# State space block: loads, bias, sums, matrices and residuals rearranged

**Trace summary.** How to read it: one execution, slowest core, us unless ns; L and a number is a source line. 1 busy time by engine, 2 the same in 40 slices (tenths; PEclk the granted TensorE clock), 3 DMA queues, 4 the chain that set the end, 5 groups by cost and what they waited for, 6 DMA issues and landing times. The chain is left out here.

```text
span 1124.4 us, 26105 instructions
## 1 busy us (share of the span) xinstructions
PE 952.0 (85%) x8765; PEld 614.2 (55%) x8765; DVE 822.1 (73%) x2063; ACT 700.1 (62%) x1459; POOL 471.8 (42%) x539
## 2 busy tenths in 40 slices
PE   4675799999999999998787899994966768999994
PEld 2342333334343333343455687784755557999991
DVE  5888989999999999986676555555696874644444
ACT  3696277778788877776465566673702656666660
POOL 5807222223322111222557745562403176776442
PEclk9886599999999999997888999996978767999996
DMA  7235202111111100001211322547266233332216
GB/s 212 80 111 190 100 30 74 42 40 40 47 50 51 47 31 30 3 9 32 60 61 53 92 80 74 169 124 250 62 160 171 57 104 93 83 105 76 63 56 232
DMA packets 102426, 96.85 MB, mean 86 GB/s; under 512 B 15181, under 2 KB 85672, under 8 KB 102296
## 3 DMA queue, kind: packets, MB, share of 16 engines
q1 hardware_dynamic: 88048, 75.13, 23.1%
q0 software_dynamic: 8640, 17.84, 4.6%
q10 hardware_dynamic: 5608, 2.21, 0.7%
HBM read 60.05 MB, written 34.82 MB: 84 GB/s over the span
## 5 line engine op out<-in xcount | busy, mean ns | idle before, releaser
L598 DVE TENSOR_REDUCE part<-sps 128x2 f32<-128x1024 f32 (+2 forms) x307 | 327.4, 1113 | 25.4 <-PE sps L586 15.8
L1150 ACT ACTIVATE prob<-tpa 128x1024 f32<-128x1024 f32 (+1 forms) x208 | 192.8, 927 | 51.4 <-PE tpa L1096 49.4
L945 POOL TENSOR_SCALAR_AFFINE_SELECT prob<-prob 128x512 f32<-128x512 f32 x128 | 81.2, 647 | 319.3 <-ACT prob L1150 319.3
L2066 POOL DMA_INDIRECT yk<-yo,place x142 | 145.0, 1021 | 106.6 <-ACT yo L2095 86.2
L1116 PE MATMUL ops<-prob,vs 128*32 128x512 f32 (+3 forms) x1536 | 160.9, 507 | 0.3 <-POOL prob L945 0.3
L692 POOL DMA_INDIRECT xg<-pair,slot x128 | 126.0, 984 | 79.8 <-DVE slot L1677 41.7
L1150 ACT ACTIVATE prob<-tpb 128x512 f32<-128x512 f32 (+1 forms) x224 | 126.8, 566 | 40.7 <-PE tpb L1096 40.7
L579 PE MATMUL sps<-pair 48*128 48x512 bf16 (+2 forms) x734 | 132.6, 338 | 10.1 <-DVE part L598 7.8
L2185 PE MATMUL banks<-xT,y 128*128 128x128 f32 x852 | 109.0, 279 | 1.4 <-ACT xT L2075 0.6
L2123 DVE COPY place<-xt 128x1 uint32<-128x1 uint32 x142 | 21.6, 152 | 117.1 <-ACT esg L2089 77.7
L2185 PEld LDWEIGHTS banks<-xT,y 128*128 128x128 f32 x852 | 102.9, 195 | 2.4 <-issue 1.4
(11 more groups left out here) (421 smaller groups left out, 1874.8 us busy)
## 6 DMA issues: line engine op xcount, KB each, us to landing
xt<-xg SPq DMA_DIRECT2D x142, 65.0 KB
qk<-term SPq DMA_DIRECT2D x24, 256.0 KB, 2.6
pair<-qk SPq DMA_DIRECT2D x64, 96.0 KB
arena<-kpad SPq DMA_DIRECT2D x6, 1024.0 KB, 12.4
powers<-powr SPq DMA_DIRECT2D x8, 516.0 KB, 5.7
pair<-powers SPq DMA_DIRECT2D x8, 516.0 KB, 4.6
pair<-qk SPq DMA_DIRECT2D x64, 64.0 KB
pair<-yk SPq DMA_DIRECT2D x8, 512.0 KB, 6.9
```

The source lines that it names most:

```text
L598: return nc.vector.tensor_reduce(to, src, AX.X, ALU.max, negate=True)
L945: nc.gpsimd.affine_select(out=blk, in_=blk, pattern=[[0, HQ], [1, P]], compare_op=ALU.is_ge, fill=0.0, base=0, channel_multiplier=-1).then ...
L1150: nc.scalar.activation(prob[:, at:at + len(units), 0:n], slot_of(t, m)[:, :, 0:n], ACT.Exp, scale=float(HD) ** -0.5).then_inc(exp_done, 1)
L2066: nc.gpsimd.indirect_dma_start(out=d.yk, out_offset=bass.IndirectOffsetOnAxis(ap=place[:, u:u + 1], axis=0), in_=yo[u][:], in_offset=None) ...
```

**Timings so far.**

- time, median of 3 runs: 1122.77 us (1121.54 to 1124.97)
- profiled execution: its time, its span: 1125.85 us, 1124.4 us
- busy over the span: PE 85%, DVE 73%, ACT 62%, POOL 42%
- last scatter of layer 0 issued (GpSimd): 764.11 us
- first output load issued, last one: 766.55, 770.11 us
- block of the state space layer starts working: 771.0 us
- last copy of projected rows starts (ScalarE): 810.60 us, 1.03 us long
- states start (TensorE): 811.73 us
- fifth and sixth matrix issued: 817.45 us
- TensorE waits for matrices 5, 6, 7, 8 until: 823.6, 828.3, 831.9, 835.3 us
- last coefficient of the states written (VectorE): 842.4 us
- next block's first work: 858.85 us
- granted TensorE clock, 762 to 771, 771 to 785, 785 to 800 us: 0.73, 0.62, 0.95
- the same, 820 to 838, 838 to 860 us: 0.71, 0.89

**Task.**

```python
x = x + gb * _L0_ffn_ref(h, ...)                 # two expert outputs per token, weighted, and a shared expert
h = _layernorm(x) * (1 + ca) + sa
x = x + ga * _L1_attn_ref(h, ...)

def _L1_attn_ref(x, in_W, in_b, log_dt, C, log_A_real, A_imag, D_skip, glu_W, glu_b, out_W, out_b):
    x_in = x @ in_W.T + in_b
    u = jnp.swapaxes(x_in, 1, 2)
    ...
    K = jnp.exp(dtA[:, :, None] * jnp.arange(Lseq))          # Lseq = 128, 32 states per channel
    k = 2.0 * jnp.einsum('hn,hnl->hl', Ceff, K).real
    y = irfft(rfft(u, n) * rfft(k, n), n)[..., :Lseq]        # a causal convolution within 128 tokens
    y = y + u * D_skip[:, None]                              # (x comes in with length 1024)
    y = gelu(y, approximate=False)
    z = jnp.einsum('oh,bhl->bol', glu_W, y) + glu_b[None, :, None]
    a, g = jnp.split(z, 2, axis=1)
    y = swapaxes(a * sigmoid(g), 1, 2)
    return y @ out_W.T + out_b + x
```

**Patch.** The loads of the expert outputs move from the end of the block before to the start of the state space block, with the wait for the last scatters. The bias of the input projection, so far an fp32 product of the identity with the bias, becomes one bf16 product: VectorE splits the bias into three bf16 pieces that lie in three rows, and a matrix of ones adds them. TensorE adds the two expert outputs of half batches 6 and 7 in two banks of PSUM. Twelve of the 16 turns come first and the other four behind the first transposes. The fifth matrix gets a buffer of its own and is loaded after six half batches are summed; the other three follow behind the states. Gelu has four result buffers, it had two. GpSimd's residuals are gone: VectorE does half batches 0 to 2 ahead of the recurrence and 3 to 7 behind it.

```diff
--- before.py
+++ after.py
@@ -2312,13 +2312,28 @@
         gs = slice(n * GI, (n + 1) * GI)
         sp.dma_start(w.powr4[:, :, gs, :], d.powers[:, :, gs, :]).then_inc(w.p_in, 16)
 
-    def combine(dve, s):
+    outputs_summed = sem("outputs_summed")
+    SUMMED = (6, 7)
+    halves = lambda s: gat[s].rearrange("p (j k c) -> p k j c", k=2, c=C)
+
+    def add_outputs(pe, s, out):
+        pe.wait_ge(got[s], 16)
+        for k in range(2):
+            ins = nc.tensor.matmul(out.rearrange("p (j c) -> p j c", j=4), w.ident[:], halves(s)[:, k], start=k == 0, stop=k == 1)
+        ins.then_inc(outputs_summed, 1)
+
+    def combine(dve, s, both=None):
         v = nc.vector
         dve.wait_ge(got[s], 16)
         pair = gat[s].rearrange("p (j k c) -> p j k c", k=2, c=C)
         a0, a1 = pair[:, :, 0, :], pair[:, :, 1, :]
-        link(v.tensor_tensor(a0, a0, a1, ALU.add))
-        link(v.tensor_tensor(a0, a0, w.gate[:, 1, s // 2:s // 2 + 1, :].to_broadcast([P, 4, C]), ALU.mult))
+        src = a0
+        if s in SUMMED:
+            dve.wait_ge(outputs_summed, s - SUMMED[0] + 1)
+            src = both.rearrange("p (j c) -> p j c", j=4)
+        else:
+            link(v.tensor_tensor(a0, a0, a1, ALU.add))
+        link(v.tensor_tensor(a0, src, w.gate[:, 1, s // 2:s // 2 + 1, :].to_broadcast([P, 4, C]), ALU.mult))
         xs = w.x[:, 4 * s:4 * s + 4, :]
         v.tensor_tensor(xs, xs, a0, ALU.add).then_inc(x_done, 1)
 
@@ -2328,7 +2343,7 @@
 
     made = Work()
     made.load, made.combine, made.statistics, made.x_done, made.var_done = load, combine, statistics, x_done, var_done
-    made.powers = powers
+    made.powers, made.add_outputs, made.summed = powers, add_outputs, SUMMED
     return made
 
 
@@ -2349,13 +2364,11 @@
             def _(sp):
                 routed.sync(sp)
                 experts.sync(sp)
-                for u in range(UN):
-                    sp.wait_ge(w.y_out[layer][u], 16 * len(range(u, NTILE, UN)))
                 if layer == 0:
                     sp.wait_ge(experts.sh_added, NB)
-                    for s in range(2 * NB):
-                        w.first.load(sp, s)
                 else:
+                    for u in range(UN):
+                        sp.wait_ge(w.y_out[layer][u], 16 * len(range(u, NTILE, UN)))
                     combined.sync(sp)
 
             @block.gpsimd
@@ -2708,17 +2721,24 @@
         matrix = lambda x, at: x[:, at:at + CI * P].rearrange("p (c l) -> p c l", l=P)
         flat, vflat = arena[:].rearrange("p a x -> p (a x)"), vr[:].rearrange("p n a g l -> p (n a g l)")
         low = [matrix(flat, u * CI * P) for u in range(4)]
-        tz = low + [matrix(vflat, (2 + u) * CI * P) for u in range(2)] + low[0:2]
+        tz = low + [matrix(w.room, 0)] + [matrix(vflat, (2 + u) * CI * P) for u in range(2)] + low[0:1]
         qc = vflat[:, 0:4 * NG * NT].rearrange("p (k g t) -> p k g t", k=4, g=NG)
         hflat = h_all[:].rearrange("p t g a b -> p (t g a b)")
         hT = [hflat[:, u * ST:(u + 1) * ST] for u in range(2)]
-        yl = [x.rearrange("p (g l) -> p g l", g=GI) for x in (q.rearrange("p k g a b -> p (k g a b)"), y_odd)]
+        late = [flat[:, CI * P + u * ST:CI * P + (u + 1) * ST] for u in range(2)]
+        yl = [x.rearrange("p (g l) -> p g l", g=GI) for x in (q.rearrange("p k g a b -> p (k g a b)"), y_odd, *late)]
+        sflat = s_all[:].rearrange("p t g a b -> p (t g a b)")
+        rest = [sflat[:, u * C:(u + 1) * C] for u in range(2)]
+        piece = [sflat[:, (2 + u) * C:(3 + u) * C].bitcast(BF16)[:, 0:C] for u in range(3)]
+        inb_rows = sb("inb_rows", [P, C], BF16)
 
         i_step, r_step = sem("i_step"), sem("r_step4")
-        EARLY, ON_POOL = 2, 4
+        EARLY = 3
         pool_normed, last_normed = sem("pool_normed"), sem("last_normed")
-        modr_set, x_added = sem("modr_set"), sem("x_added")
-        TURNED = [0, 7, 9, 12, 2 * NI]
+        modr_set = sem("modr_set")
+        TURNED = [0, 12, 2 * NI, 2 * NI, 2 * NI]
+        turn_bank = lambda k: bank[:, 4 + (k % 4 if k < NI else k % 2), :]
+        sum_bank = lambda s: bank[:, s, :]
         tr_done, hT_done, u_ps, u_out = (sem("str_done"), sem("shT_done"), sem("u_ps"), sem("u_out"))
         s_ps, s_out, hc_done = sem("s_ps4"), sem("s_out4"), sem("hc_done")
         root_done = sem("c_root")
@@ -2726,7 +2746,8 @@
         shifted, norm_done, turn_ps, turn_out = sem("shifted4"), sem("norm4"), sem("turn_ps"), sem("turn_out")
         tz_in = [sem(f"tz_in{n}") for n in range(NI)]
         t_ps, y_ps, y_out = sem("t_ps"), sem("y_ps"), sem("y_out4")
-        y_st = [sem(f"y_st{u}") for u in range(2)]
+        y_st = [sem(f"y_st{u}") for u in range(4)]
+        b_step, inb_set = sem("b_step"), sem("inb_set")
         with nc.Block(no_gpsimd_drain=True) as block:
             @block.sync
             def _(sp):
@@ -2734,20 +2755,25 @@
                     src = bass.AP(d.kpad.tensor, n * (CI * 2 * P) + 1, [[1, P], [2 * P, CI], [1, P]])
                     sp.dma_start(tz[n], src).then_inc(tz_in[n], 16)
 
+                for u in range(UN):
+                    sp.wait_ge(w.y_out[0][u], 16 * len(range(u, NTILE, UN)))
+                for s in range(2 * NB):
+                    w.first.load(sp, s)
                 for n in range(4):
                     matrix_in(n)
+                sp.wait_ge(x_done, 6)
+                matrix_in(4)
                 sp.wait_ge(s_ps, NI)
-                for n in (4, 5):
+                for n in (5, 6):
                     matrix_in(n)
-                for n in (6, 7):
-                    sp.wait_ge(t_ps, n - 5)
-                    matrix_in(n)
+                sp.wait_ge(t_ps, 1)
+                matrix_in(7)
                 for n in range(NI):
                     sp.wait_ge(y_out, n + 1)
                     dst = bass.AP(d.yt.tensor, n * (CI * TOK), [[P, P], [CG * TOK, GI], [1, P]])
-                    sp.dma_start(dst, yl[n % 2]).then_inc(y_st[n % 2], 16)
-                for u in range(2):
-                    sp.wait_ge(y_st[u], 16 * (NI // 2))
+                    sp.dma_start(dst, yl[n % 4]).then_inc(y_st[n % 4], 16)
+                for u in range(4):
+                    sp.wait_ge(y_st[u], 16 * (NI // 4))
 
             @block.vector
             def _(dve):
@@ -2781,15 +2807,25 @@
                     v.transpose(dst, src).then_inc(s_out, 1)
 
 
+                b_link = Chain(dve, b_step)
+                b_link(v.tensor_copy(piece[0], inb[:]))
+                b_link(v.tensor_tensor(rest[0], inb[:], piece[0], ALU.subtract))
+                b_link(v.tensor_copy(piece[1], rest[0]))
+                v.tensor_tensor(rest[1], rest[0], piece[1], ALU.subtract)
+                b_link(v.tensor_scalar(piece[2], piece[1], m.ident[:, 1:2], None, ALU.mult))
+                b_link(v.scalar_tensor_tensor(out=piece[2], in0=piece[0], scalar=m.ident[:, 0:1], in1=piece[2], op0=ALU.mult, op1=ALU.add))
+                v.scalar_tensor_tensor(out=inb_rows[:], in0=rest[1], scalar=m.ident[:, 2:3], in1=piece[2], op0=ALU.mult,
+                                       op1=ALU.add).then_inc(inb_set, 1)
+
                 combine(dve, 0)
                 combine(dve, 1)
                 statistics(dve, 0)
                 for b in range(NB):
                     if b + 1 < NB:
-                        combine(dve, 2 * b + 2)
+                        combine(dve, 2 * b + 2, sum_bank(6))
                     shifts(b)
                     if b + 1 < NB:
-                        combine(dve, 2 * b + 3)
+                        combine(dve, 2 * b + 3, sum_bank(7))
                         statistics(dve, b + 1)
                 dve.wait_ge(shifted, NB)
                 for t in range((NB - 1) * TPB, NB * TPB):
@@ -2799,6 +2835,9 @@
                 link(v.tensor_tensor(w.moda[:, 0], w.moda[:, 0], m.outb[:].rearrange("p (o c) -> p o c", o=1).to_broadcast([P, NB, C]), ALU.add))
                 v.tensor_tensor(w.moda[:, 0], w.moda[:, 0], w.gate[:, 2], ALU.mult)
                 v.tensor_tensor(w.moda[:, 1], w.moda[:, 1], w.gate[:, 2], ALU.mult).then_inc(modr_set, 1)
+                for s in range(EARLY):
+                    residual(s)
+                    into_x(s)
                 for n in range(NI):
                     states_out(n)
                 dve.wait_ge(s_out, NI)
@@ -2817,6 +2856,7 @@
 
 
                 PIECE = NG // 4
+                dve.wait_ge(t_ps, 5)
                 for k in range(4):
                     gs = slice(k * PIECE, (k + 1) * PIECE)
                     hr, hi = (h_all[:, :, gs, a, :].rearrange("p t g b -> p g b t") for a in range(2))
@@ -2829,7 +2869,7 @@
                     v.tensor_tensor(h_c[:, gs, 0, :], qc[:, 0, gs], qc[:, 1, gs], ALU.subtract)
                     v.scalar_tensor_tensor(out=h_c[:, gs, 1, :], in0=qc[:, 2, gs], scalar=-1.0, in1=qc[:, 3, gs], op0=ALU.mult,
                                            op1=ALU.subtract).then_inc(hc_done, 1)
-                for s in range(ON_POOL, 2 * NB):
```

(33 more changed lines are left out.)

**Forecast.** No engine alone bounds the state space block (764 to 859 us); front, middle and end gains let the next block start near 851 instead of 858.85, 7.9 us saved: 1122.8 to 1114.8 us, range 1110.5 to 1119.5.

**Outcome.** The edit hardly moved the run time (-0.47%).

| | before | after |
|---|---|---|
| time, median of 20 runs each | 1125.31 us (1120.60 to 1131.89) | 1119.03 us (1113.99 to 1127.18) |
| ratio of after to before | | 0.9953, 95% interval 0.9937 to 0.9969 |
| profiled execution: its time, its span | 1125.85, 1124.4 us | 1120.95, 1119.6 us |

The ratio is a gain of 5.3 us of 1125.3, between 3.5 and 7.1 us: faster by half a percent, and two thirds of the 7.9 us forecast. (The two medians alone differ by 6.3 us; the text goes by the ratio.) The single runs of one kernel spread over 11 to 13 us, so the block itself is read from the traces, as a stretch from the start of the last scatter of layer 0 (the last write of its expert outputs to DRAM, by GpSimd) to the next block's first IOTA. It was 764.11 to 858.87 us, 94.8 us. After the change it is 763.58 to 852.48 us, 88.9 us: 5.9 us shorter. There is one trace of each kernel.

A forecast was written before the change was run, and what follows sets the result against it.

The forecast's parts named there:

- The front: Block start to recurrence: states start some 3.7 us earlier, the recurrence gains about 3.3 us over 818.28.
- two more copies ahead of the second root: Front: with 2 us of sums on TensorE, these copies eat part of the gain; no size of their own given.
- three residuals ahead of the recurrence: End of the front: 6.2 us at 0.69 us an operation, holding VectorE a little before the recurrence.
- its earlier start: Start of the front: VectorE's first sum still waits for its load, issued no earlier, and gains about 1 us.
- the two adds taken from it: Front: two adds of 0.69 us each leave VectorE.
- The middle: Recurrence to state products: three matrices behind the states instead of four; products start near 830.6 instead of 837.15, 6.5 us gained.
- The end: Products take 16.4 us; Gelu waits for no store, which lands near 850; VectorE ends at 850.2, next block near 851.
- The feared case: Block end: 1.64 us not from GpSimd; 16 VectorE operations end at 865, about 7 us late, 1129 us; slower overall 0.04.
- The bias: Front, TensorE: each 1.02 us pair of bias records shrinks to about a quarter, 0.7 us saved on each of four blocks.

**Why the prediction was right in direction and half too large.**

Measured: 1125.3 us before, 1119.0 us after, ratio 0.9953, a gain of 5.3 us (3.5 to 7.1); 1114.8 us was forecast from a time before of 1122.8, a gain of 7.9 us, half as much again as came. In the traces the state space block, from the last scatter of layer 0 to the next block's first work, went from 94.8 to 88.9 us.

**The main cause of the gain is the fifth matrix, together with VectorE's shorter end.** Two paths end the block: the state products with the last Gelu and its store, and VectorE with its residuals. Before, the stores ended it at 94.8 us behind the last scatter, and VectorE stood at 93.2. After, VectorE ended it at 88.9, its own work done at 88.6. Neither path alone could have given the 5.9 us.

On the stores' path four transfers of 1 MB stood one behind the other between the states and the state products; now three do. With the fifth matrix again issued behind the states and all else as changed, the state products started 3.3 us later and the block took 92.2 us instead of 88.9. That is 3.3 of the 5.9 us, the largest single part, of which 1.2 us went with products that ran at a lower granted clock (0.74 against 0.92 over their first 8 us). The time ratio was 0.9977 (0.9949 to 1.0005) against 0.9953 (0.9937 to 0.9969), a gain of 2.6 us instead of 5.3; the intervals overlap, so the times point the same way but do not settle it.

On VectorE's path the time from its last coefficient to its end fell from 14.9 to 11.0 us, though it holds five residuals there instead of four, since none of its operations runs beside GpSimd any more; the first three residuals are done ahead of the recurrence. With the residuals of half batches 0 to 3 given back to GpSimd the block was 1.5 us longer, with the fp32 bias 1.0 us, with the sums on VectorE no longer (88.8 against 88.9 us). Moving the loads alone, in the kernel before, shortened the block by 2.0 us, of which 0.8 us is in the front. The parts interact, so these figures need not add up to 5.9. The four result buffers of Gelu were not undone by themselves; before, its last waited 2.66 us for a store, after the change none did.

**The front, up to the start of the recurrence, was the step that failed.** The forecast had the states start 3.7 us earlier and the recurrence 3.3 us earlier. It took "two more copies ahead of the second root" as a small loss, and three residuals ahead of the recurrence as a small delay (0.4 us, the difference of the two figures). Counted from the last scatter, the states started 2.5 us earlier and the recurrence only 0.8 us earlier, so 1.2 us were lost ahead of the states and 1.3 us in them. VectorE's path runs from the recurrence to the end of the block, and its end came 2.5 us later than forecast (88.6 us behind the scatter; 850.2 in the forecast meant 86.1).

The first mis-sized term is the placing of the turns (the transposed powers of the states, which TensorE makes and ScalarE copies). Four of them stand behind the first transposes, and their four copies (2.63 us) ahead of the second root on ScalarE. VectorE waited 4.1 us in all for ScalarE's square roots, before 0.9 us, which ate its earlier start (0.4 us, not 1 us) and the two adds taken from it (1.4 us). With all 16 turns ahead of the transposes the wait at the second reciprocal, 2.2 us, was gone, the states started 5.1 us earlier than before, the block took 85.7 us and the kernel 1117.4 us at a ratio of 0.9916 (0.9882 to 0.9949) to before. Those 3.2 us are more than the block fell short of its forecast (88.9 us; the forecast of 7.9 us meant 86.9). Some 0.6 us of them went with a higher granted clock in the states (1.00 against 0.69) and are not assigned to the turns. The square root ran at 788.35, right behind the last of the four copies, though its input had been ready since VectorE's last operation on it at 784.4. The Trainium skill, "TensorE: Matmul & The Clock Gate", section "Architectural detail: the array is 16× 32×32, not 1× 128×128", says that ScalarE and VectorE work through their queues strictly first in, first out. The trace agrees.

**The three residuals ahead of the recurrence** are the second mis-sized term. They held VectorE to 812.3 us and TensorE's states for 2.42 us, and turned the 2.5 us gained in the front into 0.8 us: 1.7 us where the forecast had 0.4. With the residuals of half batches 0 to 3 on GpSimd the recurrence started 2.4 us sooner, at a granted clock of 1.00 in the states. Some 0.6 us of either figure can be the clock and not the residuals: the second half of the states ran at 0.69 in the profile of the change and at 1.00 before it, and the same states behind the same stop took 0.6 us less at 1.00.

**Adds taken off VectorE bought nothing that could be seen.** The forecast counted 1.4 us for the two adds that TensorE does now. With them back on VectorE the block took 88.8 us, and VectorE's waits for roots fell by the same 1.4 us.

**The middle** was right in what would leave the path and wrong in what would then lead. The products were to start 6.5 us earlier and started 3.9 us earlier. They were released by VectorE's first coefficients at 832.7 us, 0.3 us after TensorE had finished the last matrix. Both were late for the same reason: the recurrence starts and the last three matrices are issued when the states are done. With all turns first the products started 7.1 us earlier than before.

**The end** came as forecast in kind. Gelu waited for no store, and VectorE's residuals took 0.69 us an operation. The products took 15.1 us where 16.4 had been forecast; in the other kernels they took 15.8 to 16.7 us, so this need not come from the change, and it did not show, since VectorE ended last, at 852.1 us. The feared case, that the 1.64 us of VectorE's operations before the change does not come from GpSimd, did not occur: with GpSimd's residuals back, VectorE's operations beside them took 1.64 to 1.75 us again, and the block 90.4 us. The Trainium skill, "GPSIMD Engine Reference", section on key points, says that GpSimd shares its SBUF interfaces with VectorE, with contention for VectorE instructions that have two inputs in SBUF. The trace agrees: these additions and products have two, and they go back to 0.69 us when GpSimd is done.

**The bias** was sized well and worth less than forecast. The forecast had 0.7 us saved on each of four projections; a bias product holds TensorE for 0.22 us instead of 0.86 us. The Trainium skill, "FP8 and Floating Point Precision", section on TensorE's precision, says that true fp32 takes four passes through the array; the ratio here, 3.9, agrees. With the fp32 bias back the states started 3.2 us later but the block was only 1.0 us longer, since VectorE was busy with its early residuals when they came. (Its states ran at a granted clock of 1.00, so at an equal clock the block might have been up to 0.6 us longer still.)

**What to carry to other kernels.**

When several engines hand work round in a ring, the price of a move is read at each hand-over, not from the busy time it adds: four copies of 0.6 us in front of a 0.2 us square root on an in-order engine cost VectorE 2.2 us. Work put into an engine's idle time costs what it runs past the moment at which the engine is next wanted: here three residuals (6.2 us) put into waits of 8.6 us still held TensorE for 2.42 us. Count from the time the filler can begin, not from the length of the gap. The largest single part here was one transfer fewer between a producer and its consumer: look at what is issued serially behind a late event, and find one piece a buffer of its own. And where two paths end a block within 2 us of each other, as here, shortening one of them gives no more than the distance to the other.

**What the runs showed of the hardware that was not expected.**

The second half of the states ran at a granted clock of 0.69 (part at 1.2 GHz, part at 2.4 GHz) after the change and 1.00 (2.4 GHz) with all turns first, behind the same idle time of TensorE (2.42 us); the state products ran at 0.92 or 0.74 over their first 8 us, behind the same work. That moved single steps by 0.6 to 1.2 us. Why the clock differed was not tried, and with one trace of each kernel it is not known how often it does.

A VectorE operation on 128x512 with both inputs in SBUF took 0.69 us alone and 1.64 to 1.75 us beside the same kind of operation on GpSimd, whose own took 1.27 us alone and 1.60 us beside VectorE.

Outside the block that was changed, nearly equal code took between 265.0 and 268.4 us from the next block to the end in the eight profiles, and 760.4 to 770.5 us up to the last scatter. Differences of 1 to 3 us between kernels of this length are therefore read from the changed stretch in the traces, with the timed ratios beside them.
